# Expert products with the weights moving on two column halves, in an attention and mixture-of-experts kernel

## What was changed

The 64 experts are divided into two sides of 32. For gate and up, the 56 own tokens (padded to 64 columns) are the stationary operand, the weights move, 384 columns (192 of gate, 192 of up) at a time, and the two sides write to partitions 0 to 63 and 64 to 127 of one bank. A piece is now four products, and all sixteen pieces lie in the loop. The hidden values come out with tokens on partitions, so 24 blocks of 128x128 are turned by TensorE and copied back by ScalarE. GpSimd multiplies silu and up, four parts of 768 columns. All splits are gone: the 48 down products are float32, with 64 stationary columns and 256 moving, alternating between the two sides, whose results are added at the end; the residual enters as a product with the identity. The routing weights are masked in two small operations and turned in eight blocks. The order of a few VectorE stages of the last tiles changes too.

```diff
-GE = 4
-GROUPS = E // GE
+SIDES, SR = 2, 64
+GE, FS = 4, 32
+SUB = F // FS
+GROUPS = E // (SIDES * GE)
+SIDE_F = GROUPS * GE * F
+JOBS = 16
+JF = SIDE_F // JOBS
 FIN = 4
-PER = GROUPS // FIN
-SUB, FS = 3, 32
-WD_GROUPS = 2
-WD_PIECES = GROUPS // WD_GROUPS
-WD_GROUP = SUB * H
-PIECE = 2 * KH * GE * F
-SPLIT_FROM = WD_GROUPS
-SPLIT = GROUPS - SPLIT_FROM
-RING = 7
-LOW_BY_POOL = (0, 1, 2, 3, 4, 5, 6, 9, 12)
-LOW_BY_VECTOR = (7, 8, 10, 11, 13)
+PART = SIDE_F // FIN
+TURNS = SIDE_F // 512
+WD_PIECES = GROUPS
+PIECE = 2 * KH * SIDES * JF
 RAW = 4
-JOB_STEPS_OF = {2: (4, 5), 3: (0, 4, 5), 4: (0, 4, 5), 5: (0, 4, 5), 6: (0, 4, 5), 7: (0,)}
+JOB_STEPS_OF = {2: (4, 5), 3: (0, 4, 5), 4: (0, 4, 5), 5: (0, 4, 5), 6: (0, 4, 5), 7: (0, 4, 5)}
...
         def gu_bank(job):
-            return PS[:, job_bank(job), 0:SUB * 2 * S].rearrange("p (s u t) -> p s u t", s=SUB, u=2)
+            return PS[:, job_bank(job), 0:2 * JF]
...
                 pool.wait_ge(silu_ready, i + 2)
-                part = h_gu[:, i * GROUPS // FIN:(i + 1) * GROUPS // FIN]
-                nc.gpsimd.tensor_tensor(part[:, :, :, 0], part[:, :, :, 0], part[:, :, :, 1], ALU.mult).then_inc(hid_ready, 1)
-            def split_lo(n):
-                pool.wait_ge(wd_hi_ready, n + 1)
-                nc.gpsimd.tensor_tensor(wd_split[:, n % RING, 1], wd_group(n), wd_split[:, n % RING, 0].bitcast(F32),
-                                        ALU.subtract).then_inc(wd_lo_ready, 1)
-            split_lo(0)
-            split_lo(1)
+                part = gu_sb[:, :, i * PART:(i + 1) * PART]
+                nc.gpsimd.tensor_tensor(part[:, 0], part[:, 0], part[:, 1], ALU.mult).then_inc(hid_ready, 1)
+            pool.wait_ge(silu_ready, 1)
+            nc.gpsimd.tensor_tensor(sh_gu[:, 0], sh_gu[:, 0], sh_gu[:, 1], ALU.mult).then_inc(hid_ready, 1)
+            hidden_part(0)
             token_roots(NT - 2, False)
-            split_lo(2)
-            split_lo(3)
+            hidden_part(1)
             token_roots(NT - 1, True)
             token_roots(NT - 1, False)
-            pool.wait_ge(silu_ready, 1)
-            nc.gpsimd.tensor_tensor(sh_gu[:, 0], sh_gu[:, 0], sh_gu[:, 1], ALU.mult).then_inc(hid_ready, 1)
-            for i in range(EARLY_PARTS):
-                hidden_part(i)
-            for n in (4, 5, 6):
-                split_lo(n)
-            for i in range(EARLY_PARTS, FIN):
-                hidden_part(i)
-            for n in LOW_BY_POOL[RING:]:
-                split_lo(n)
+            hidden_part(2)
+            hidden_part(3)
...
                 else:
-                    nc.scalar.copy(h_gu[:, job - 1], gu_bank(job)).then_inc(gu_saved, 1)
+                    nc.scalar.copy(gu_sb[:, :, (job - 1) * JF:job * JF], gu_bank(job).rearrange("p (u f) -> p u f", u=2)
+                                   ).then_inc(gu_saved, 1)
...
             def silu_part(i):
-                act.wait_ge(gu_saved, (i + 1) * GROUPS // FIN + 1)
-                part = h_gu[:, i * GROUPS // FIN:(i + 1) * GROUPS // FIN, :, 0]
+                act.wait_ge(gu_saved, (i + 1) * JOBS // FIN + 1)
+                part = gu_sb[:, 0, i * PART:(i + 1) * PART]
                 nc.scalar.activation(part, part, ACT.Silu).then_inc(silu_ready, 1)
-            def split_hi(n):
-                if n == 0:
-                    act.wait_ge(s_psum, B * TC)
+            def hidden_turned(i):
+                act.wait_ge(hT_psum, i + 1)
+                if i == 0:
                     act.wait_ge(v_psum, B * 2)
-                _, loaded, value = wd_place((SPLIT_FROM + n) // WD_GROUPS)
-                act.wait_ge(loaded, value)
-                after(act, wd_used, n - RING + 1)
-                nc.scalar.copy(wd_split[:, n % RING, 0], wd_group(n)).then_inc(wd_hi_ready, 1)
-            def hidden_hi(i):
-                act.wait_ge(h_ready, i + 1)
-                g0, g1 = split_groups(i)
-                nc.scalar.copy(h_split(g0, g1)[:, :, :, 0], h_gu[:, g0:g1, :, 0]).then_inc(h_hi_ready, 1)
-            split_hi(0)
-            split_hi(1)
-            for n in (2, 3, 4):
-                split_hi(n)
+                part = slice(i * 512, (i + 1) * 512)
+                nc.scalar.copy(hT[:, part], PS[:, i]).then_inc(hT_saved, 1)
+            silu_shared()
+            for i in range(FIN):
+                silu_part(i)
+            nc.scalar.activation(warm[:], ident[0:1, 0:1], ACT.Exp)
             tokens_turned(NT - 2)
             exp_logits(NT - 2)
-            silu_shared()
-            for i in range(EARLY_PARTS):
-                silu_part(i)
-            nc.scalar.activation(warm[:], ident[0:1, 0:1], ACT.Exp)
+            hidden_turned(0)
             tokens_turned(NT - 1)
             exp_logits(NT - 1)
-            gate_up_saved(LATE_JOBS[0])
-            split_hi(5)
-            split_hi(6)
-            nc.scalar.activation(warm[:], ident[0:1, 0:1], ACT.Silu)
-            act.wait_ge(weights_ready, 1)
-            for i in range(FIN // 2, FIN):
-                nc.scalar.copy(w_rep[:, i * PER:(i + 1) * PER], repeated_weights(i)).then_inc(wrep_late, 1)
-            gate_up_saved(LATE_JOBS[1])
-            for i in range(EARLY_PARTS, FIN):
-                silu_part(i)
-            for i in range(FIN):
-                hidden_hi(i)
-            for n in range(RING, SPLIT):
-                split_hi(n)
-            act.wait_ge(parts_psum, 1)
-            nc.scalar.copy(y_parts, y_parts_bank).then_inc(parts_saved, 1)
+            for i in range(1, TURNS):
+                hidden_turned(i)
+            act.wait_ge(weights_ready, 2)
+            nc.scalar.copy(w_rep[:, HALF_GROUPS:], repeated_weights(1)).then_inc(wrep_late, 1)
+            act.wait_ge(y_psum, 1)
+            nc.scalar.copy(y_other, y_bank[SR:SR + S]).then_inc(y_half, 1)
...
             token_first(NT - 2)
+            token_delta(NT - 1)
             token_second(NT - 2)
-            token_delta(NT - 1)
             token_moments(NT - 1)
             token_first(NT - 1)
+            token_second(NT - 1)
             route(NT - 2, 0)
-            token_second(NT - 1)
-            for t in (NT - 2, NT - 1):
-                for stage in range(t == NT - 2, 3):
-                    route(t, stage)
+            route(NT - 2, 1)
+            route(NT - 2, 2)
+            for stage in range(3):
+                route(NT - 1, stage)
             dve.wait_ge(pos_psum, 1)
-            step(nc.vector.tensor_scalar(room_left, pos_bank, CAP - 0.5, None, ALU.is_lt))
-            nc.vector.tensor_tensor(wtok[:], wtok[:], room_left, ALU.mult).then_inc(weights_ready, 1)
-            dve.wait_ge(weights_ready, 1)
-            for i in range(FIN // 2):
-                nc.vector.tensor_copy(w_rep[:, i * PER:(i + 1) * PER], repeated_weights(i)).then_inc(wrep_ready, 1)
+            for side in range(SIDES):
+                experts = slice(side * E // 2, (side + 1) * E // 2)
+                nc.vector.scalar_tensor_tensor(out=w_sb[side * SR:side * SR + S], in0=pos_bank[:, experts], scalar=CAP - 0.5,
+                                               in1=wtok[:, experts], op0=ALU.is_lt, op1=ALU.mult).then_inc(weights_ready, 1)
+            dve.wait_ge(weights_ready, 2)
+            nc.vector.tensor_copy(w_rep[:, 0:HALF_GROUPS], repeated_weights(0)).then_inc(wrep_ready, 1)
             def weigh_hidden(i):
-                dve.wait_ge(hid_ready, i + 2)
-                dve.wait_ge(wT_psum, i + 1)
-                part = h_gu[:, i * PER:(i + 1) * PER, :, 0]
-                nc.vector.tensor_tensor(part, part, wT_part(i).unsqueeze(2).to_broadcast([128, PER, SUB, S]), ALU.mult).then_inc(h_ready, 1)
-            def hidden_lo(i):
-                dve.wait_ge(h_hi_ready, i + 1)
-                g0, g1 = split_groups(i)
-                to = h_split(g0, g1)
-                nc.vector.tensor_tensor(to[:, :, :, 1], h_gu[:, g0:g1, :, 0], to[:, :, :, 0].bitcast(F32), ALU.subtract
-                                        ).then_inc(h_lo_ready, 1)
-            weigh_hidden(0)
-            for i in range(1, FIN):
+                dve.wait_ge(hT_saved, -(-(i + 1) * PART // 512))
+                dve.wait_ge(wT_psum, i // 2 + 1)
+                part = hT[:, i * PART:(i + 1) * PART].rearrange("p (g s t) -> p g s t", g=2, s=SUB)
+                weights = wT_half(i // 2)[:, i % 2 * 2:i % 2 * 2 + 2].unsqueeze(2).to_broadcast([128, 2, SUB, 128])
+                nc.vector.tensor_tensor(part, part, weights, ALU.mult).then_inc(h_ready, 1)
+            for i in range(FIN):
                 weigh_hidden(i)
-                hidden_lo(i - 1)
-            hidden_lo(FIN - 1)
-            for n in LOW_BY_VECTOR:
-                dve.wait_ge(wd_hi_ready, n + 1)
-                nc.vector.tensor_tensor(wd_split[:, n % RING, 1], wd_group(n), wd_split[:, n % RING, 0].bitcast(F32),
-                                        ALU.subtract).then_inc(wd_lo_late, 1)
-            dve.wait_ge(y_psum, 1)
-            nc.vector.tensor_tensor(y_sb, y_bank, x1_own, ALU.add).then_inc(y_ready, 1)
```

(108 more changed lines are left out.)

59 lines of the change are left out of this document (24 added, 35 removed).

## What the kernel has to compute

```python
x = x + xattn(_layernorm(x), ctx_2048, mask)      # B, S, H = 8, 56, 256; 16 heads
x = x + ffn(_layernorm(x))                         # E, K, F = 64, 6, 96
# in ffn, x is [tokens, 256]
topk_w, topk_ids = _grouped_topk(x @ gate_w, bias) # 4 of 8 groups, then 6 of 64 experts
h = silu(einsum('ech,ehf->ecf', buf, w_gate)) * einsum('ech,ehf->ecf', buf, w_up)
out = einsum('ecf,efh->ech', h, w_down)            # each expert takes at most CAP tokens, in order
y = segment_sum(gathered * w, tok)
shared = silu(x @ ws_gate) * (x @ ws_up) @ ws_down
return y + shared
```

## The kernel as it stood

| what | value |
| --- | --- |
| time, median of 3 runs (lowest to highest) | 223.76 us (222.29 to 225.6) |
| time of the profiled execution | 225.22 us |
| its span on the slowest core; the eight cores | 223.2 us; 217.1 to 223.2 |
| TensorE, VectorE, ScalarE, GpSimd busy | 175.6, 157.0, 95.0, 57.3 us |
| gate and up products (L1343), 384 records | 50.0 us |
| GpSimd, 160 to 222 us: low parts of the down weights (L536), 4 + 3 + 2 | 7.2 + 5.9 + 3.8 us |
| GpSimd, 160 to 222 us: silu times up (L531), 4 | 6.3 us |
| last record of the chain (L1201) | 219.91 us, 0.42 us long |
| TensorE busy in 165 to 175, 175 to 185, 185 to 195 us | 1.96, 6.72, 5.07 us of 10 |

### Profiler output for the unedited kernel

The page is one execution under the profiler, slowest core; times in us unless marked ns, Lnnn a source line. Parts: engine busy times, 40 slices in busy tenths (PEclk is TensorE's granted clock), DMA queues, the critical chain, the costliest instruction groups (busy, mean ns, idle before and its releaser), DMA issues.

```text
span 223.2 us, 4243 instructions; the slowest of 8 cores (217.1 to 223.2 us)
## 1 busy us (share of the span) xinstructions
PE 175.6 (79%) x1620; PEld 153.7 (69%) x1620; DVE 157.0 (70%) x436; ACT 95.0 (43%) x148; POOL 57.3 (26%) x55
## 2 busy tenths in 40 slices
PE   0477859949849999999999999999613480979983
PEld 0476748837738998999999999999411370865881
DVE  3743753499698499958399467465898989869490
ACT  2327544625424636344724543422540180644630
POOL 4324101090041040041040040100073477512150
PEclk9999695996976999999999999999955555555999
DMA  6894459995350376397376017307693003003000
GB/s 133 163 291 136 115 159 308 341 338 235 106 169 3 106 245 213 105 314 282 101 231 270 32 30 274 128 0 278 207 351 153 3 6 137 1 13 128 3 0 18
DMA packets 11016, 34.20 MB, mean 153 GB/s; under 512 B 1978, under 2 KB 5248, under 8 KB 10992
## 3 DMA queue, kind: packets, MB, share of 16 engines
q1 hardware_dynamic: 10150, 33.70, 45.2%
q10 hardware_dynamic: 842, 0.18, 1.2%
HBM read 33.82 MB, written 0.06 MB: 152 GB/s over the span
## 4 chain that ended last, share of the span: by engine, by line
PE 49%; DVE 19%; POOL 2%; ACT 1%; issue 1%; DVEq 0%; ACTq 0%
PE PS L1343 18%; PE PS L1251 7%; PE PS L1224 6%; PE PS L1233 5%; PE PS L1242 5%; DVE biased L992 3%; PE PS L1520 2%; DVE room_r L1198 2%; DVE xn L834 2%; DVE rden L937 2%; PE PS L1533 1%; PE PS L1300 1%; ACT room_r L744 1%; POOL rstd L449 1%; DVE stats L823 1%
## 5 line engine op out<-in xcount | busy, mean ns | idle before, releaser
L1343 PE MATMUL PS<-ownT,w_raw 128*128 128x56 f32 x384 | 50.0, 293 | 0.0
L1343 PEld LDWEIGHTS PS<-ownT,w_raw 128*128 128x128 f32 x384 | 48.8, 209 | 0.8
L592 ACT ACTIVATE room_p<-PS,sc_bias,sc_scale 125x896 f32<-125x896 f32 (+1 forms) x24 | 26.3, 1097 | 34.1 <-PE PS L1242 34.1
L449 POOL TENSOR_TENSOR rstd<-var_eps,neg_half 112x1 f32<-112x1 f32 (+2 forms) x13 | 8.9, 685 | 99.8 <-DVE var_eps L829 99.8
L1224 PE MATMUL PS<-room_r,room_w 128*128 128x376 f32 x96 | 25.4, 413 | 8.7 <-POOL room_r L464 4.6
L1251 PE MATMUL PS<-room_p,v_sb 125*64 125x112 f32 (+1 forms) x384 | 26.0, 281 | 4.5 <-DVE room_p L912 2.3
L1224 PEld LDWEIGHTS PS<-room_r,room_w 128*128 128x128 f32 x96 | 20.4, 238 | 10.3 <-POOL room_r L464 5.0
L1251 PEld LDWEIGHTS PS<-room_p,v_sb 125*64 125x64 f32 (+1 forms) x384 | 20.5, 147 | 8.6 <-issue 4.2
L1233 PE MATMUL PS<-room_w,room_r 128*125 128x256 f32 (+1 forms) x144 | 23.1, 309 | 0.0
L912 DVE TENSOR_SCALAR room_p<-room_p 125x896 f32<-125x896 f32 (+1 forms) x24 | 20.6, 857 | 3.0 <-ACT room_p L592 2.7
L1242 PE MATMUL PS<-q_bd,k_sb 32*125 32x112 f32 (+1 forms) x384 | 18.9, 316 | 2.9 <-ACT room_p L592 1.4
(11 more groups left out here) (157 smaller groups left out, 268.6 us busy)
## 6 DMA issues: line engine op xcount, KB each, us to landing
w_raw<-in_wgu SPq DMA_DIRECT2D x16, 768.0 KB, 5.3
room_x<-in_head SPq DMA_DIRECT2D x16, 562.5 KB, 5.2
w_raw<-in_wd SPq DMA_DIRECT2D x4, 768.0 KB, 5.0
room_x<-in_tail SPq DMA_DIRECT2D x8, 375.0 KB, 6.7
room_x<-in_wd SPq DMA_DIRECT2D x2, 768.0 KB, 8.2
room_p<-in_wd SPq DMA_DIRECT2D x2, 768.0 KB, 6.0
x_sb<-in_x SPq DMA_DIRECT2D x1, 448.0 KB, 12.2
room_a<-in_wq SPq DMA_DIRECT2D x1, 256.0 KB, 3.0
```

The lines of the kernel that those rows point to most:

```text
L449: nc.gpsimd.tensor_tensor(rstd[0:rows, i0:i1], var_eps[0:rows, i0:i1], neg_half[0:rows, i0:i1], ALU.pow).then_inc(rstd_ready, 1)
L592: return nc.scalar.activation(p[0:rows].rearrange("p r j x -> p r (j x)"), score_banks(rows), ACT.Exp, bias=sc_bias[0:rows, b, chunk:chunk ...
L1343: ins = mm(dst[:, s, u], w[:, u, k, s], ownT[:, k], start=(k == 0), stop=(k == KH - 1))
```

## Expected

The prediction took TensorE to bound the attention loop and VectorE's router to be the chain behind it. From 223.8 us it took 11 (loop), 7 (router) and 5 us (tail), giving 201 us, range 192 to 212 us.

## On the chip

The kernel now needs 8.1% less time.

The changed kernel takes 206.24 us (median of 4 runs, 205.03 to 208.51) where the kernel before, beside it, took 224.03 us. The ratio is 0.919, with a 95% interval of 0.909 to 0.929. The profiled execution took 205.03 us; the span of its slowest core is 202.8 us (195.8 to 202.8 over the eight), where it was 223.2 us (217.1 to 223.2). One of the four runs was disturbed and is left out of the ratio.

What follows compares the result with a forecast made beforehand.

Steps and rivals of the forecast that it cites:

- likeliest case: Whole kernel: 223.8 us less 11, 7 and 5 gives 201 us; faster by over 2% had chance 0.90.
- the gain of the loop: Attention loop: products fall from 38 us to 21 to 27 us; after some waits for VectorE, 11 us gained.
- The price of a piece: Loop's gate and up products: four overlapping products of 384 columns cost 1.3 to 1.7 us a piece, before 2.75 us.
- The rival: Long products on column halves don't overlap: loop products 41 us for 38, down products up to 40, kernel 229 us; slower 0.05.
- The router: Behind the loop: GpSimd holds VectorE out, an addition takes 6.71 us; fewer GpSimd operations take 7 us off the chain.
- The tail: Place products to last addition: 18 us for 23 us, 5 off; down products 10 us at full clock, 20 at half.

## Review

### Why the prediction was right, and where its terms were off

The time, 206.2 us, lies in the range of 192 to 212 us, 5 us above the likeliest case of 201 us. Its mechanisms were right in kind. One of its three terms, the gain of the loop, was twice too large: it took 3 us for TensorE's waits and nothing for TensorE's clock in the loop. The other two were somewhat small, and that the sum came near is in part luck.

**The main cause.** The kernel became 17.8 us faster (224.03 to 206.24 us) for two reasons that runs show. First, expert products on alternating column halves run two at a time: with both sides forced onto one half the loop grew by 6.3 us, the stretch behind the place products by 12.2 us, and the kernel took 220.6 instead of 206.2 us. Second, GpSimd lost its nine low splits, and GpSimd holds VectorE up: with nine such operations put back, results unused, the router behind the loop took 38.5 instead of 26.1 us, and with the four remaining multiplications narrowed it took 20.5 us. A third reason is read from the chain and not tested by a run: in the tail, behind the place products, nothing is split any more. With both sides on one half the float32 products made the tail 30.2 us long, more than the 25.5 us with the splits, so this gain hangs on the first reason.

**The price of a piece: right.** The prediction took the price of a gate and up piece from the value products, which already used alternating halves, and came to 1.3 to 1.7 us, with 21 to 27 us for 16 pieces. Measured: 2.80 us for two pieces, 23.0 us in all, after 39.1 us for 14 pieces in the loop. The rival, in which long products don't overlap, was priced at 41 us for the loop's products. No row gives the 41 us; they are about twice the lower bound of the price from the value products (42 us). With both sides on one half for 13 of the 16 pieces all sixteen took 39.7 us, 2.7 us for one of the 13, so 16 would take about 44 us (an estimate). The rival was about the right size and was not what the chip did. The Trainium skill (TensorEngine Tiling (Array Packing), Key Properties) says that different tiles of the array can load weights and multiply in parallel; these runs agree, at 1.93 times for twelve float32 products of 256 columns (5.34 against 2.76 us).

**What the loop makes of it: the step that was mis-sized.** The prediction let 11 of about 14 us reach the loop; of 16.1 us saved the loop kept 5.2 us (86.3 to 81.1 us, median of the cores; 5.1 us on core 0). The missing 11.0 us of core 0 are 7.0 us of waits, 3.0 us of clock and 1.0 us of other TensorE records. TensorE's idle time in the loop rose from 2.3 to 9.3 us, 5.5 us of it in two waits for tokens that VectorE normalises at the end of its chain. And TensorE's clock, 1.00 over the whole loop before, was 0.96: with those turns put one step later the same records took 68.9 instead of 71.9 us, at a clock of 1.00, and the loop fell to 76.7 us; where the clock was 0.96 in that run too, on core 3, it took 79.7 us. That less work for TensorE doesn't shorten the loop any more was seen by leaving out half of the gate and up products, 11.5 us: the loop took 81.6 to 81.9 us on four cores and 84.5 to 84.7 us on the others, with more waits and the clock down to 0.71 in one stretch of 10 us. What paces it is a chain through VectorE, GpSimd and TensorE: with GpSimd's low part of the context narrowed, VectorE's clips of 1.02 us on average took 0.62 us and the loop took 72.0 us. TensorE's own speed stays in that chain: in one execution of the changed kernel the loop took 81.2 us where TensorE was busy 71.9 us (clock 0.96) and 79.6 us where it was busy 70.4 us (clock 0.98). The row to read for this was VectorE's 33.9 busy of 50 us before the change: it looked like room, but part of it stood, as the two waits show, in one chain from a sequence's last weights through its normalisation to the token turn.

**The router: right in kind, a little small.** The prediction read a 112x64 addition of 6.71 us as VectorE held out by GpSimd and took 7 us off; the stretch fell by 8.6 us (34.7 to 26.1 us). The sum can be made from the chain of the kernel before: instructions of 3.06, 3.57, 6.71, 1.10 and 1.16 us that last 0.2 to 0.4 us otherwise, 15.6 us where 1.3 us would do; in the changed kernel 2.02, 3.57 and 0.93 us, 6.5 us where 1.0 us would do. The difference of 14.3 and 5.5 us is 8.8 us. The 5.5 us are still there to be had: with the multiplications narrowed, the router fell by 5.6 us. The Trainium skill (SBUF — State Buffer, Who interferes with whom) says that a VectorE instruction with two SBUF inputs, or in a two-port mode, shares a port pair with GpSimd, and that the one that comes second is blocked for the whole of the other's instruction. The traces agree that VectorE stands still: the 6.71 us addition ends within 0.1 us of GpSimd's operation at 186.45 us (188.33 and 188.25 us). It was held not over one operation but over four large ones in a row, three multiplications and a split.

**The tail: right, a little small.** The prediction took 18 us from the place products to the last addition, between 10 us of down products at full clock and 20 us at half. On the slowest core it was 17.1 us; the down products took 11.4 us from first to last record there and 10.2 us on six other cores. The 10 us at full clock is a lower bound like that of the piece: by the row of the value products, eight of 112 columns in 0.99 us, 48 products of 256 columns come to at most 13.6 us. They were busy 10.6 us on core 0. The clock had risen from 0.66 (180 to 190 us) to 1.00 (190 to 200 us), with the turns of the hidden values and of the weights ahead of them. Gone from the chain of the tail are the splits, 2.7 us of ScalarE and 4.7 us of VectorE between the products. No run puts them back, so their share of the tail's gain is read from the chain and not measured alone. Over the median of the cores the tail gave 7.5 us, against 5 foreseen.

**The sum.** 11 + 7 + 5 = 23 us were expected. 5.2 + 8.6 + 7.5 = 21.3 us came on the median core: the errors of the terms, 5.8 us too much and 4.1 us too little, nearly cancel, which is luck. The slowest core, which the prediction did not treat, gained 20.4 us in the profiled executions, 223.2 to 202.8 us. The device time gained 17.8 us by the medians; the profiled execution of the changed kernel was the fastest of its four, and why the executions differ as they do stays open.

### What to carry to other kernels

Price a saving on the busiest engine by what stands right behind it: when that engine has 16 us less to do, look for the chain of the next one from iteration to iteration, and expect much of the saving to end in waits there, and some in a lower clock. A GpSimd operation nobody waits for is not free when VectorE is on the chain; look for VectorE instructions whose duration varies tenfold at the same shape, and set their ends beside GpSimd's. Where few rows meet large weights, products on two column halves of TensorE with the weights moving cost about half per column of what they cost on one half (here 2.76 against 5.34 us), and this kernel could then afford float32 without splitting operands.

### What the runs showed of the hardware beyond that

Taking 11.5 us of products away from TensorE left a loop no shorter, and more than 3 us longer on four cores of eight (81.1 us in the changed kernel, 81.6 to 81.9 and 84.5 to 84.7 us after). The granted clock was 0.96 over the changed kernel's loop on core 0, and 0.90 with half of the products, 0.83 and 0.71 in parts of it. How much of the growth is the clock was not separated from the waits, which rose too. The other way round, moving two waits took only 1.5 us of standing still away and gave back 4.5 us on core 0, 3.0 us of it since the clock was 1.00; that happened on six cores of eight, and on the other two the clock stayed at 0.96. The clock of a loop can thus differ between cores that run the same instructions side by side, and the loop follows it: 76.7 us at 1.00 and 79.7 us at 0.96. The Trainium skill (TensorE: Matmul & The Clock Gate, HAM oscillation — how this bites in real kernels) tells of TensorE losing its clock at waits for DMA inside a loop. These runs agree in kind alone: the clock was lower in the loop with more waits, but the waits are for VectorE, at most 2.8 us long, and the mean clock fell to 0.96 only.
